# Depth first order for a fused audio tower, the FFN's transposed rows scaled by VectorE into SBUF, three x buffers instead of four

### What is the reference?

```python
h = _L0_tok_ref(x, Wq, bq, Wk, bk, Wv, bv, Wo, bo)      # 16 heads of 16 features per row of 256
h = h + _L0_attn_ref(_layernorm(h), ...)                # unit vectors, sin and cos, powers of a tanh, softmax(phi phi^T * decay / temp)
...
def _L0_ffn_ref(x, W_fc, ln_w, ln_b, W_proj):           # x = _layernorm(h)
    h = einsum('btd,hd->bth', x, absmean(W_fc))         # 256 -> 1024, weights cut to -1, 0, 1
    h = gelu(h, approximate=False)
    h = layernorm(h, ln_w, ln_b)                        # over the 1024
    return einsum('bth,dh->btd', h, absmean(W_proj))    # 1024 -> 256
h = h + _L0_ffn_ref(_layernorm(h), ...)
```

### What was edited?

The transposed hidden rows of a half (128 x 512) are multiplied by the layer norm's weight in one VectorE instruction that writes the product `gn` to SBUF; ScalarE then copies it rounded to `gh`, and VectorE subtracts `gh` from `gn`. Before, ScalarE and VectorE each read the PSUM bank in four pieces of 128 columns with the weight as a scale. The next `widen` into a bank waits for `gn` alone. The x buffers go from four to three. The lists of all engines and the order of the loads are new; of the lists only the loads and parts of TensorE's are shown.

```diff
-XB = 4
+XB = 3
...
+        gn = [sb(f"gn{i}", [P, HC, P]) for i in range(2)]
...
-            load(0, 0); load_projection(); load(0, 1); load_rest(); load_merged(); load_join(); load(1, 0); load(1, 1)
-            load(2, 0); load(2, 1); load_narrow(); load(3, 0); load(3, 1); load_scale(); load(4, 0); load(4, 1)
-            load_widen(); load(5, 0); load(5, 1); load(6, 0); load(6, 1); load(7, 0); load_features(); load(7, 1)
-            store(0); store(1); store(2); store(3); store(4); store(5); store(6); store(7)
+            load(0, 0); load_projection(); load_merged(); load(0, 1); load_join(); load_rest(); load(1, 0)
+            load_widen(); load(1, 1); load(2, 0); load(2, 1); load(3, 0); load(3, 1); load(4, 0); load(4, 1)
+            load(5, 0); load_features(); load(5, 1); load(6, 0); load_scale(); load_narrow(); load(6, 1); load(7, 0)
+            load(7, 1); store(0); store(1); store(2); store(3); store(4); store(5); store(6); store(7)
...
             def high_hidden(t, j):
-                act.wait_ge(gt_ready, 2 * t + j + 1)
+                act.wait_ge(gn_ready, 2 * t + j + 1)
                 after(act, ff_ready, t - 1)
-                if t == 0 and j == 0:
-                    act.wait_ge(lnc_split, 2)
-                for m in range(4 * j, 4 * j + 4):
-                    last = a(gh[t % 2][:, m, :], hidden_bank(t, j)[:, P * (m % 4):P * (m % 4) + P], ACT.Copy, scale=lnwc[:, m:m + 1])
-                last.then_inc(gh_ready, 1)
-
+                a(gh[t % 2][:, 4 * j:4 * j + 4, :], gn[t % 2][:, 4 * j:4 * j + 4, :], ACT.Copy).then_inc(gh_ready, 1)
...
-            turn_z2(0); mix(1); project(7, 1); widen(0, 0); turn_z2(1); context(5, s_less, 7); widen(0, 1)
-            turn_unit(1); widen(1, 0, gl_ready, 1); angles(1); scores(7, c_kept, 6); join(5, k_kept, 8)
...
-            values(4, va_kept, 4); turn_phi(1); turn_hidden(1, 0, glo_ready, 1); gram(1); narrow(0, 0, va_kept, 5)
...
-            narrow(4, 1); mix(7); turn_z2(6); narrow(5, 0, res_ready, 5); widen(6, 0, glo_ready, 9); turn_z2(7)
-            widen(6, 1, glo_ready, 10); turn_hidden(6, 0, gl_ready, 13); widen(7, 0, glo_ready, 11)
-            widen(7, 1, glo_ready, 12); narrow(5, 1); turn_hidden(6, 1, gl_ready, 14); turn_hidden(7, 0, gl_ready, 15)
-            turn_hidden(7, 1, gl_ready, 16); narrow(6, 0, res_ready, 6); narrow(6, 1); narrow(7, 0, res_ready, 7)
...
+            project(0, 0); project(0, 1); scores(0); turn_output(); project(1, 0, k_kept, 1); project(1, 1)
+            merge_weights(); total_magnitude(0); scores(1, s_less, 1); project(2, 0, k_kept, 2); column_means()
+            project(2, 1); merge_join(); context(0, s_less, 2); project(3, 0, k_kept, 3); project(3, 1)
+            scores(2, c_kept, 1); join(0, k_kept, 4); values(0); context(1, s_less, 3); join(1, hs_kept, 1)
+            project(4, 0, hs_kept, 2); project(4, 1); turn_scale(); context(2, c_kept, 2); total_magnitude(1)
+            values(1, va_kept, 1); join(2, k_kept, 5); scores(3, c_kept, 3); turn_unit(0); angles(0)
+            values(2, va_kept, 2); project(5, 0, hs_kept, 3); scores(4, s_less, 4); project(5, 1); narrow_bias()
+            powers(0); spread_bias(); context(3, s_less, 5); turn_phi(0); gram(0); join(3, k_kept, 6)
+            scores(5, c_kept, 4); turn_weights(0); project(6, 0, hs_kept, 4); mix(0); project(6, 1); turn_z2(0)
+            turn_weights(1); context(4, s_less, 6); values(3, va_kept, 3); mix(1); widen(0, 0); widen(0, 1)
+            context(5, c_kept, 5); turn_hidden(0, 0, gl_ready, 1); turn_z2(1); turn_hidden(0, 1, gl_ready, 2)
+            join(4, k_kept, 7); turn_unit(1); widen(1, 0, gn_ready, 1); angles(1); widen(1, 1, gn_ready, 2)
+            project(7, 0, hs_kept, 5); project(7, 1); turn_hidden(1, 0, gl_ready, 3); powers(1)
+            turn_hidden(1, 1, gl_ready, 4); scores(6, c_kept, 6); join(5, k_kept, 8); turn_phi(1)
+            narrow(0, 0, va_kept, 4); gram(1); scores(7, s_less, 7); narrow(0, 1); turn_weights(2); turn_weights(3)
+            mix(2); narrow(1, 0, res_ready, 1); narrow(1, 1); turn_z2(2); mix(3); values(4, res_ready, 2)
...
+            narrow(4, 0, va_kept, 8); turn_z2(6); narrow(4, 1); widen(6, 0, gn_ready, 9); turn_z2(7)
+            widen(6, 1, gn_ready, 10); turn_hidden(6, 0, gl_ready, 13); widen(7, 0, gn_ready, 11)
+            turn_hidden(6, 1, gl_ready, 14); narrow(5, 0, res_ready, 5); narrow(5, 1); turn_hidden(7, 0, gl_ready, 15)
+            widen(7, 1, gn_ready, 12); narrow(6, 0, res_ready, 6); turn_hidden(7, 1, gl_ready, 16); narrow(6, 1)
+            narrow(7, 0, res_ready, 7); narrow(7, 1)
...
+            def scale_hidden(t, j):
+                dve.wait_ge(gt_ready, 2 * t + j + 1)
+                after(dve, glo_ready, 2 * (t - 2) + j + 1)
+                if t == 0 and j == 0:
+                    dve.wait_ge(lnc_split, 2)
+                v.tensor_tensor(gn[t % 2][:, 4 * j:4 * j + 4, :], hidden_bank(t, j).rearrange("p (m n) -> p m n", n=P),
+                                lnwc[:, 4 * j:4 * j + 4].unsqueeze(2).to_broadcast([P, 4, P]), ALU.mult).then_inc(gn_ready, 1)
+
             def low_hidden(t, j):
                 dve.wait_ge(gh_ready, 2 * t + j + 1)
                 after(dve, ff_ready, t - 1)
-                for m in range(4 * j, 4 * j + 4):
-                    last = v.scalar_tensor_tensor(glo[t % 2][:, m, :], hidden_bank(t, j)[:, P * (m % 4):P * (m % 4) + P], lnwc[:, m:m + 1],
-                                                  gh[t % 2][:, m, :].bitcast(F32), ALU.mult, ALU.subtract)
-                last.then_inc(glo_ready, 1)
+                v.tensor_tensor(glo[t % 2][:, 4 * j:4 * j + 4, :], gn[t % 2][:, 4 * j:4 * j + 4, :],
+                                gh[t % 2][:, 4 * j:4 * j + 4, :].bitcast(F32), ALU.subtract).then_inc(glo_ready, 1)
```

More of the change, by code:

```diff
@@ L262, in audio_tower @@
         fc_ready, gl_ready, st3_ready, mv3_ready = sem("fc_ready"), sem("gl_ready"), sem("st3_ready"), sem("mv3_ready")
-        var3_ready, rs3_ready, gt_ready = sem("var3_ready"), sem("rs3_ready"), sem("gt_ready")
+        var3_ready, rs3_ready, gt_ready, gn_ready = sem("var3_ready"), sem("rs3_ready"), sem("gt_ready"), sem("gn_ready")
         mc_ready = sem("mc_ready")
@@ L405, in less_columns @@
                 pool.tensor_tensor(h1[t % 4][:, :], mc[:, :], h1[t % 4][:, :], ALU.add).then_inc(h1_less, 1)
[L407 to L416, removed]
+            constants(); mask_v(0); mask_v(1); mask_v(2); root1(0); bias_h0(0); mask_v(3); root1(1); root_norm(0)
+            mask_v(4); root_norm(1); root1(2); mask_v(5); bias_h0(1); root1(3); root_norm(2); bias_h0(2); root2(0)
+            mask_v(6); root_norm(3); root2(1); bias_h0(3); root3(0); less_mean(0); bias_residual(0); bias_residual(1)
+            less_columns(0); root1(4); root3(1); root_norm(4); less_mean(1); mask_v(7); root1(5); less_columns(1)
+            root2(2); root_norm(5); bias_h0(4); bias_residual(2); bias_residual(3); root2(3); root3(2); less_mean(2)
+            root1(6); root_norm(6); less_columns(2); root1(7); bias_h0(5); root3(3); root_norm(7); less_mean(3)
+            root2(4); less_columns(3); bias_h0(6); root2(5); bias_residual(4); bias_h0(7); root3(4); less_mean(4)
+            root2(6); less_columns(4); root3(5); less_mean(5); bias_residual(5); bias_residual(6); less_columns(5)
+            bias_residual(7); root2(7); root3(6); less_mean(6); less_columns(6); root3(7); less_mean(7)
+            less_columns(7)
         @block.scalar
@@ new lines, in _ @@
+            keep_k(0); keep_q(0); magnitudes(0); keep_output(); keep_k(1); exp_scores(0); keep_q(1); keep_w2()
+            exp_scores(1); keep_k(2); keep_join(); keep_q(2); keep_context(0); temperature(); keep_k(3); exp_scores(2)
+            keep_context(1); keep_q(3); charge(0); keep_k(4); magnitudes(1); unit(0); keep_context(2); unit(1)
+            keep_q(4); keep_unit(0); charge(1); keep_angles(0); exp_scores(3); sines(0); keep_k(5); keep_powers(0)
+            exp_scores(4); keep_phi(0); keep_context(3); keep_q(5); exp_logits(0); charge(2); keep_weights(0)
@@ new lines, in _ @@
+            exp_scores(5); exp_logits(1); unit(2); high_z2(0); keep_weights(1); keep_context(4); gelu(0, 0); keep_k(6)
+            gelu(0, 1); keep_q(6); unit(3); high_z2(1); high_hidden(0, 0); high_hidden(0, 1); charge(3); keep_unit(1)
+            mean_columns(0); keep_angles(1); gelu(1, 0); gelu(1, 1); keep_context(5); sines(1); keep_k(7)
+            keep_powers(1); keep_q(7); high_hidden(1, 0); keep_phi(1); exp_scores(6); high_hidden(1, 1); exp_logits(2)
+            exp_logits(3); unit(4); keep_weights(2); mean_columns(1); charge(4); keep_weights(3); high_z2(2)
@@ new lines, in _ @@
+            exp_scores(7); gelu(2, 0); high_z2(3); gelu(2, 1); unit(5); charge(5); keep_unit(2); keep_context(6)
+            keep_angles(2); high_hidden(2, 0); sines(2); gelu(3, 0); keep_powers(2); keep_context(7)
```

(62 more changed lines are left out.)

77 lines of the change are left out of this document (removed).

### Where does the old version spend its time?

One profiled execution on the slowest core, in us unless ns is written; L12 is line 12 of the kernel. 1 busy time (PEld: TensorE's weight loads), 2 busy tenths in 40 slices (PEclk: granted clock), 3 DMA queues, 4 the chain that ended last, 5 costly groups with the idle time before them and its releaser, 6 DMA issues.

```text
span 172.2 us, 7369 instructions
## 1 busy us (share of the span) xinstructions
PE 142.8 (83%) x3026; PEld 100.6 (58%) x3026; DVE 108.7 (63%) x355; ACT 96.2 (56%) x233; POOL 60.3 (35%) x118
## 2 busy tenths in 40 slices
PE   0488689948989559999999999999977897779973
PEld 0247346524665446676775776767844775557962
DVE  0012134220298454689898788999898977878981
ACT  2012330319281401283753789977999869997870
POOL 0004021004000063490735708348553546027570
PEclk9999999985896996999999999999999999999999
DMA  5999999999977100000000000010000000000011
GB/s 179 377 416 423 413 419 423 415 419 424 367 266 214 55 4 4 4 10 4 4 4 6 6 4 4 0 36 4 2 0 30 2 30 4 30 0 32 6 38 54
DMA packets 5251, 22.08 MB, mean 128 GB/s; under 512 B 993, under 2 KB 2657, under 8 KB 2914
## 3 DMA queue, kind: packets, MB, share of 16 engines
q1 hardware_dynamic: 5218, 21.62, 32.2%
HBM read 20.56 MB, written 1.05 MB: 126 GB/s over the span
## 4 chain that ended last, share of the span: by engine, by line
PE 58%; issue 14%; DVE 13%; ACT 10%; DMA 3%; SPq 0%; DVEq 0%; ACTq 0%
PE p_ka L599 11%; PE p_s L622 11%; PE p_qv L599 10%; PE p_f L722 6%; DVE hidden L1159 5%; ACT hidden L567 5%; PE p_ka L648 4%; PE p_g L659 3%; DMA col<-in_cols 3%; PE p_g L741 3%; PE p_m L796 1%; ACT L531 1%; ACT qm L467 1%; PE p_m L755 1%; PE p_f L729 1%
## 5 line engine op out<-in xcount | busy, mean ns | idle before, releaser
L338 POOL TENSOR_SCALAR vm<-qt,col 128x256 f32<-128x256 f32 x16 | 16.0, 1008 | 39.3 <-DVE qt L958 26.1
L599 PE MATMUL p_ka<-xt,wq 128*32 128x256 f32 x256 | 21.6, 447 | 8.0 <-DMA col<-in_cols 6.6
L599 PE MATMUL p_qv<-xt,wq 128*32 128x256 f32 x256 | 20.2, 427 | 0.0
L741 PE MATMUL p_g<-pr,hidden 128*128 128x256 f32 x128 | 18.5, 289 | 1.2 <-DVE res L1168 0.6
L958 DVE STREAM_TRANSPOSE qt<-p_qv 128x512 f32<-128x512 f32 x8 | 5.7, 716 | 21.1 <-PE p_qv L599 21.1
L599 PEld LDWEIGHTS p_ka<-xt,wq 128*32 128x32 f32 x256 | 8.9, 126 | 15.9 <-DMA col<-in_cols 6.6
L741 PEld LDWEIGHTS p_g<-pr,hidden 128*128 128x128 f32 x128 | 16.0, 188 | 3.0 <-DVE res L1168 1.0
L1159 DVE SCALAR_TENSOR_TENSOR hidden<-p_f,lnwc,hidden 128x128 fp32r<-128x128 f32 x48 | 13.4, 344 | 2.5 <-ACT hidden L567 2.5
L622 PE MATMUL p_s<-pt,vm 32*32 32x16 f32 x1024 | 10.9, 182 | 4.8 <-issue 4.8
L622 PEld LDWEIGHTS p_s<-pt,vm 32*32 32x32 f32 x1024 | 9.9, 107 | 8.3 <-issue 8.3
L622 PE MATMUL p_s<-ks,qm 32*32 32x16 f32 x1024 | 10.7, 180 | 4.3 <-issue 3.0
(11 more groups left out here) (175 smaller groups left out, 321.0 us busy)
## 6 DMA issues: line engine op xcount, KB each, us to landing
xt<-in_x SPq DMA_DIRECT2D x16, 1024.0 KB, 16.2
pr_raw<-in_w_proj SPq DMA_DIRECT2D x1, 1024.0 KB, 19.3
fc_raw<-in_w_fc SPq DMA_DIRECT2D x1, 1024.0 KB, 25.8
out<-res SPq DMA_DIRECT2D x8, 128.0 KB, 1.7
pk<-in_packed SPq DMA_DIRECT2D x1, 641.0 KB, 8.2
pk<-in_packed SPq DMA_DIRECT2D x1, 289.0 KB, 7.1
wa<-in_packed SPq DMA_DIRECT2D x1, 256.0 KB, 8.1
wc_raw<-in_w_comb SPq DMA_DIRECT2D x2, 80.0 KB, 4.2
```

Of the source, the lines that this page charges most:

```text
L338: last = pool.tensor_scalar(vm[t % 2][:, :, h, :].rearrange("p (b l) d -> p b l d", l=HL), vs, col[:, COL_MASK + h:COL_MASK + h + 1], None ...
L599: last = mm(bank_[32 * q:32 * q + 32, base:base + C], wq[:, which, k, l, :], xt[t % XB][:, l, k, q, :], start=(start and k == 0), stop=(st ...
L741: last = mm(p_g[:, 0:E], half[:, m, :], pr[:, m, :], start=(m == 0 and n == 0), stop=(m == HC - 1 and n == 1))
```

### How fast was the old version?

| what | value |
|---|---|
| median of 2 runs | 175.0 us (173.2 to 176.8) |
| the profiled execution | 174.01 us, its span 172.2 us |
| TensorE busy | 142.8 us (83%) |
| VectorE busy | 108.7 us (63%) |
| ScalarE busy | 96.2 us (56%) |
| GpSimd busy | 60.3 us (35%) |
| DMA | 22.08 MB, about 420 GB/s until some 52 us, then nearly none |
| mean granted TensorE clock | 0.96 |

### What happened to the run time?

New time over old: 1.0525, so slower.

The changed kernel is slower: median 184.8 us of 11 runs (182.5 to 188.3) against 176.4 us of 10 runs of the kernel before (173.2 to 180.5). The profiled execution of after took 186.04 us, its span is 184.2 us, 12.0 us over the span of before. The ratio of the runs within 1.5% of the fastest of their kernel is 1.0525, 95% interval 1.044 to 1.0609, and the profiled execution of after is not among them, so the 12.0 us overstate the change by some 3 us.

The account below looks back on a forecast made before the run. The prediction took loads to bound the kernel up to 56 us, then TensorE, with VectorE almost level. Recovered idle TensorE time, -5 us, and longer VectorE work, +1.5, gave -3.5 and 171.5 us, range 166 to 177.

Parts of the forecast that it names:

- what counts is how much idle TensorE time the order recovers: Behind the loads, from 56 us: the new order recovers a third of 16 us of idle TensorE time, -5 us.
- Three x buffers: 0.: Loads: three x buffers gate the last loads on earlier projections, but those tiles are wanted long after, so 0 us.
- VectorE +3.8 us, ScalarE -7.7 us: Split of hidden rows, 16 halves: VectorE 1.36 us a half for 1.12, ScalarE 0.48 less; 1.5 us of time given back.
- a PSUM bank free some 1.6 us earlier: Split: PSUM bank free after 0.68 us, not 2.25, so the next widening product starts some 1.6 us earlier.
- VectorE takes all its 3.8 us on the path: Strongest way to a slower result: VectorE at 90% adds all 3.8 us, the new order gains nothing; about 179 us.

### Why was the prediction wrong?

The prediction was 171.5 us, range 166 to 177; the kernel took 184.8. The main cause: behind the loads TensorE stopped inside its runs of small matmuls, at places 256 instructions apart in its list, where a packet of instructions comes in, and then worked at half clock. Between 64 and 100 us it did 25.4 us of work, counted at full clock, where the kernel before did 34.1. Of the 8.7 us between them, some 5.0 went in three such stops, of which the kernel before has none there, 3.1 in more time at half clock, and about 0.7 in waits for data. They are most of the 12.0 us between the two profiled spans. In the whole kernel TensorE was busy at half clock for 35.1 us instead of 15.9, but half of that growth lies ahead of 23 us and cost little: by 40 us the changed kernel had done 23.2 us of work, the kernel before 24.1.

**The step that failed: "what counts is how much idle TensorE time the order recovers", a third of 16 us, -5 us.** Idle time did not fall; it rose from 29.4 to 31.5 us. Between 56 and 140 us the kernel before had 7.8 us of idle TensorE time, and the changed one 8.7. Of the 7.8, two stops for instructions, 1.9 us at 59 us and 2.0 us at 64 us, were half, and those are no waits for data, which is what the order was to serve better. The sum also held the granted clock as it was, 0.96 to 1.00 in these stretches; in the changed kernel it was 0.83 to 0.96. So the forecast had no term for either part of the cause.

**What shows the cause.** With the kernel before left in its order, loads and split, 34 tiny matmuls ahead of its first one, which shift its instructions by about 136 places, took it from 175.0 to 186.4 us, more than the change did. In the changed kernel with four x buffers (182.9 us), 40 overlapping repeats of small matmuls behind 62 us took the stops at 83, 89 and 127 us away (one of 1.5 us at 130 us came), and the time fell to 179.5 us; from the context stage of tile 2 to that of tile 7 its profiled execution took 63.7 us at full clock, against 71.2 us at 0.93 without the shift, and between 64 and 100 us it did 33.7 us of work, against 28.6. Filling such a shift up to 256 instructions brought the stop in the context stage of tile 6 back, after the same 99 records and for the same 1.89 us as in the changed kernel, with half clock behind it, 3.4 us in all. So the loss in the middle lies mainly not in what the new order waits for, but in where its instructions are cut. By the medians, removing it is shown for about 3.4 us of the whole change. The Trainium skill, "Runtime: NRT & Kernel Launch", section "Instruction fetch mechanics", says that instructions are fetched in 16 KiB blocks of 256, one ahead of the one being executed, and that the crossing is "mostly hidden". The trace agrees on the blocks (24 packets of 16 KB for 6149 instructions), and not on the rest here: by that sentence the shifts would be worth little, and they were worth -3.4 and +11.4 us. The Trainium skill, "TensorE: Matmul & The Clock Gate", section "What's actually happening", describes throttled as the default state which activity releases; 0.50 behind a stop and 1.00 again after some us of work agree.

**"Three x buffers: 0."** Probably mis-sized: going back to four took the changed kernel from 184.8 to 182.9 us, so 1 to 2 us, with ranges that overlap. The tiles are indeed wanted late, but the loads ran until 70 us instead of 57, and the profile counts the instruction packets on the same 16 DMA engines as the loads: a 2.5 us stop at 71 us is in the trace with three buffers and not in the one with four. That the loads held this packet up was not shown.

**The split, "VectorE +3.8 us, ScalarE -7.7 us".** Right in size: the groups of the split rose by 3.9 us on VectorE (0.68 + 0.69 us a half for 1.12), and ScalarE's whole busy time fell by 7.1 us. It was put down as 1.5 us of time; alone in the kernel before it measured 1.8 us (177.6 against 175.8; 3.7 against the two fastest runs there). The other half of that step, a PSUM bank free some 1.6 us earlier, had little to win: between 64 and 140 us TensorE waited 1.0 us in all for VectorE's remainder in the kernel before.

**The way to the other side, "VectorE takes all its 3.8 us on the path", 179 us.** Wrong as the cause: in the stretch that was repaired by the shift VectorE was busy 52 us with and without the loss, while TensorE stopped and slowed. That the new order gains nothing was right in its outcome.

**What stays open.** 179.5 us is still 4.1 over the kernel before on the same chip. The split explains 1.8 and the repeats about 1 of that (an estimate); the rest is not assigned. Between the two profiled executions it is 2.5 us, and nearly all of that is lost ahead of 64 us: at 40, 64 and 100 us the kernel before had done 24.1, 39.6 and 73.8 us of work, the shifted one 23.0, 37.3 and 71.0. In six of the seven kernels with the new order that were profiled, TensorE was at half clock until between 20 and 26 us, and all seven have a 2.0 us wait of the first scores stage for ScalarE's `qm` near 15 us, which is 0.6 us in before. The work done by 40 us says that little of this reaches the end; removing the wait was not tried. Half clock does not come behind stops for instructions alone: in the changed kernel with four buffers it also came at 70 us, behind two waits for data of 0.9 and 0.8 us, and behind stops of 0.7 to 1.5 us it sometimes did not come. The parts' gains (2.0 for the buffers, 3.4 for the shift, 1.8 for the split) come from different sets of runs and need not add up.

### What carries over to other kernels?

Compare matmul counts, busy time and granted clock first: a rise of TensorE's busy time at the same count is a clock story, and then the question is what stopped TensorE just ahead of each slow stretch. Stops put down to "issue" inside a run of tiny matmuls with no wait among them are worth counting through the instruction list; if they stand a multiple of 256 instructions apart, it is the places of the instructions that have to be looked at, and not only the order of the work. Where clock and loads both play in, counting the work done by a given time tells which loss reaches the end: here the slow first 23 us were made up by 40 us. And before a reordering is judged by its time, it is worth shifting the list once by a few harmless instructions: here such a shift, from its first matmul on, moved an unchanged kernel by 11 us, more than the effect under test.

### What did the runs show that was not expected?

- A stop for TensorE's own instructions took up to 4.3 us, and mostly 1.2 to 2.5 us in the runs of small matmuls behind 60 us, which pass 256 instructions (128 matmul records and their weight loads) in 1.26 us. All 37 such stops that were compared with the packets ended 1.0 to 1.6 us behind the end of one.
- The same instructions do not stop alike each time: two kernels that are identical up to some 110 us stopped at 21 us for 1.2 and 2.9 us, and at 81 us for nothing and 1.5 us. The spread of up to 8 us between runs of one kernel may come from there; this was not shown.
- A small 32x32x16 matmul repeated in one quarter of the partitions costs 61 ns, while those that go round the four quarters pass at some 17 ns each (64 start within 1.1 us).
- 30 waits that were long satisfied, put ahead of the first matmul, changed the median by -1.9 us in the new order, with ranges that overlap, and by +2.7 us in the old one.
